# Eight-core transformer-block kernel: GpSimd's eight-bit weight additions in 48 pieces of 256 columns in place of 24 of 512, with a new instruction order on every engine

## What was changed

`w_put_on` and `w_take_off` work on 256 columns in place of 512, so that each of the three weights takes 8 pieces for each pass in place of 4. The waits that count pieces go by `W_PARTS` and follow. Beside that the calls of GpSimd, TensorE, ScalarE and VectorE stand in a new order. The two table calls of ScalarE with numbers 3 and 0, which stood at the start, stand near and at the end of its list. In the diff two stretches of VectorE's list are left out.

```diff
@@ -228,7 +228,8 @@
         DOWN_BANK = (0, 2)
         HIDDEN_BANK = ((3, 7), (4, 1))
         D_BANKS = ((5, 6, 7, 0), (1, 2, 5, 6))
-        W_PARTS = HC * D // 512
+        PIECE = 256
+        W_PARTS = HC * D // PIECE
         D_PARTS = (0, 6, HC)
         T_RANGE = range(TILES)
         block = st.enter_context(nc.Block())
@@ -310,12 +311,12 @@
 
             def w_put_on(w, h):
 
-                part = slice(h * 512, (h + 1) * 512)
+                part = slice(h * PIECE, (h + 1) * PIECE)
                 G.tensor_tensor(raw8[:, w, part], raw8[:, w, part], magic[w][:, part], ALU.add)._wait_ge(E["w_mag"], w + 1).then_inc(E["w_add"], 1)
 
             def w_take_off(w, h):
 
-                part = slice(h * 512, (h + 1) * 512)
+                part = slice(h * PIECE, (h + 1) * PIECE)
                 G.tensor_tensor(w8[:, w, part], raw8[:, w, part], magic[w][:, part], ALU.subtract)._wait_ge(E["w_add"], W_PARTS * w + h + 1).then_inc(E["w_8"], 1)
 
             def b_weigh(t):
@@ -349,51 +350,75 @@
             root(0, "a")
             root(1, "a")
             w_put_on(0, 0)
+            w_put_on(0, 1)
             w_take_off(0, 0)
-            rates()
-            w_put_on(0, 1)
-            a_bias(0)
+            w_take_off(0, 1)
             w_put_on(0, 2)
-            w_take_off(0, 1)
             w_put_on(0, 3)
             w_take_off(0, 2)
+            w_put_on(0, 4)
+            w_put_on(0, 5)
+            w_put_on(0, 6)
+            w_put_on(0, 7)
+            w_take_off(0, 3)
+            w_take_off(0, 4)
+            a_bias(0)
+            rates()
+            w_take_off(0, 5)
+            a_bias(1)
             w_put_on(1, 0)
             w_put_on(1, 1)
-            w_take_off(0, 3)
+            w_take_off(0, 6)
+            root(0, "b")
             w_put_on(1, 2)
-            a_bias(1)
-            root(0, "b")
             w_put_on(1, 3)
-            root(1, "b")
+            w_take_off(0, 7)
             w_take_off(1, 0)
             w_take_off(1, 1)
+            root(1, "b")
+            w_take_off(1, 2)
+            w_put_on(1, 4)
+            w_put_on(1, 5)
+            w_take_off(1, 3)
             b_weigh(0)
+            b_mean_square(0, 0)
+            w_take_off(1, 4)
+            b_mean_square(0, 1)
+            w_take_off(1, 5)
+            w_put_on(1, 6)
+            b_rms(0)
+            w_take_off(1, 6)
+            keeps()
+            b_mean_square(1, 0)
+            b_weigh(1)
+            b_mean_square(1, 1)
+            b_down_scale(0)
+            b_rms(1)
+            w_put_on(1, 7)
             w_put_on(2, 0)
-            b_mean_square(0, 0)
-            b_mean_square(0, 1)
-            b_rms(0)
-            b_weigh(1)
-            b_down_scale(0)
-            b_mean_square(1, 0)
-            w_take_off(1, 2)
-            b_mean_square(1, 1)
-            b_rms(1)
+            w_take_off(1, 7)
+            b_down_scale(1)
+            root(0, "c")
             w_put_on(2, 1)
-            root(0, "c")
-            b_down_scale(1)
-            w_take_off(1, 3)
+            w_put_on(2, 2)
             w_take_off(2, 0)
-            keeps()
+            w_put_on(2, 3)
+            w_take_off(2, 1)
+            w_put_on(2, 4)
+            c_values_now(0)
             root(1, "c")
-            c_values_now(0)
-            w_put_on(2, 2)
-            w_take_off(2, 1)
             c_values_now(1)
             w_take_off(2, 2)
-            w_put_on(2, 3)
             root(0, "d")
+            root(1, "d")
             w_take_off(2, 3)
-            root(1, "d")
+            w_put_on(2, 5)
+            w_take_off(2, 4)
+            w_put_on(2, 6)
+            w_take_off(2, 5)
+            w_put_on(2, 7)
+            w_take_off(2, 6)
+            w_take_off(2, 7)
 
         @block.tensor
         def _(pe):
@@ -660,33 +685,33 @@
             a_turn_x(0)
             a_keys_values(0)
             a_keys_values(1)
+            a_turn_keys(0)
+            a_queries(0)
             a_turn_x(1)
-            a_queries(0)
-            a_turn_keys(0)
+            a_turn_keys(1)
             a_queries(1)
-            a_turn_keys(1)
             a_turn_queries(0)
             a_turn_queries(1)
             a_scores(0, 0)
             a_scores(0, 1)
             a_scores(1, 0)
             a_scores(1, 1)
+            w_add_rows(0)
             a_turn_maxima(0)
-            w_add_rows(0)
             a_scores_by_key(0, 0)
+            a_turn_maxima(1)
             a_scores_by_key(0, 1)
             w_add_rows(1)
-            a_turn_maxima(1)
+            a_scores_by_key(1, 0)
             a_weigh_values(0, 0)
             a_weigh_values(0, 1)
-            a_scores_by_key(1, 0)
             a_weigh_values(0, 2)
             a_weigh_values(0, 3)
             a_scores_by_key(1, 1)
             a_turn_heads(0)
             a_weigh_values(1, 0)
+            a_weigh_values(1, 1)
             w_add_rows(2)
-            a_weigh_values(1, 1)
             a_output(0)
             a_weigh_values(1, 2)
             a_weigh_values(1, 3)
@@ -703,8 +728,8 @@
             b_down(0)
             b_turn_hidden(1, 0)
             b_turn_hidden(1, 1)
+            c_turn(0)
             b_down(1)
-            c_turn(0)
             c_turn(1)
             c_turn_back(0)
             d_turn(0)
@@ -848,57 +873,55 @@
             def d_out(t):
                 A.copy(d_o[:, t, :], bank[3 + t][:, 0:D])._wait_ge(E["d_dn"], t + 1).then_inc(E["d_o"], 1)
 
+            a_take_x(0)
             load_table(2, ACT.Exp)
-            load_table(3, ACT.Gelu_apprx_tanh)
-            a_take_x(0)
-            load_table(0, ACT.Exp)
             a_take_values(0)
+            a_take_keys(0)
             a_take_values(1)
+            a_take_keys(1)
             a_take_x(1)
-            a_take_keys(0)
-            a_take_keys(1)
             a_take_queries(0)
             a_take_keys_turned(0)
+            a_take_keys_turned(1)
             a_take_queries(1)
-            a_take_keys_turned(1)
             a_take_queries_turned(0)
             w_add_columns(0, "ld_g")
             w_add_columns(1, "ld_u")
+            w_round(0, 0)
             a_exp(0, 0)
             a_exp(0, 1)
-            w_add_columns(2, "ld_d")
+            w_round(0, 1)
             a_exp(0, 2)
             a_exp(0, 3)
-            w_round(0, 0)
             w_signs(0, 0)
             a_exp(1, 0)
+            w_add_columns(2, "ld_d")
             a_exp(1, 1)
-            w_round(0, 1)
             a_exp(1, 2)
             a_take_heads(0)
             a_exp(1, 3)
             w_round(1, 0)
-            w_keep()
             w_round(1, 1)
+            w_signs(0, 1)
             w_round(2, 0)
-            w_signs(0, 1)
+            w_round(2, 1)
             a_take_heads(1)
             w_signs(1, 0)
+            b_take(0)
             w_signs(1, 1)
-            w_signs(2, 0)
-            b_take(0)
             b_silu(0, 0)
             b_silu(0, 1)
-            w_round(2, 1)
+            w_signs(2, 0)
+            b_take(1)
             b_squares(0, 0)
-            b_take(1)
             b_squares(0, 1)
             b_silu(1, 0)
+            b_silu(1, 1)
+            w_keep()
+            b_squares(1, 0)
             w_signs(2, 1)
-            b_silu(1, 1)
-            b_squares(1, 0)
+            b_take_hidden(0, 0)
             b_squares(1, 1)
-            b_take_hidden(0, 0)
             b_take_hidden(0, 1)
             b_take_hidden(1, 0)
             b_take_hidden(1, 1)
@@ -910,14 +933,16 @@
             d_gelu(0, 0)
             d_gelu(0, 1)
             d_gelu(0, 2)
+            d_take(1)
+            load_table(3, ACT.Gelu_apprx_tanh)
             d_gelu(0, 3)
-            d_take(1)
             d_gelu(1, 0)
             d_gelu(1, 1)
             d_gelu(1, 2)
             d_gelu(1, 3)
             d_out(0)
             d_out(1)
+            load_table(0, ACT.Exp)
 
         @block.vector
         def _(dve):
@@ -1157,119 +1182,119 @@
 
             statistics(0, "a", "ld_x0")
             mean_and_variance(0, "a")
-            variance(0, "a")
             a_centre(0)
+            a_keys_low(0)
+            a_values_low(0)
             statistics(1, "a", "ld_x1")
             mean_and_variance(1, "a")
+            a_keys_low(1)
+            a_centre(1)
+            variance(0, "a")
             variance(1, "a")
-            a_centre(1)
-            a_keys_low(0)
-            a_keys_low(1)
-            a_values_low(0)
+            masks()
             a_values_low(1)
             a_queries_low(0)
             a_queries_low(1)
-            masks()
+            w_powers(0)
             a_take_queries_turned(1)
-            w_powers(0)
+            w_constants(0)
             a_maxima(0, 0)
             a_maxima(0, 1)
             a_maxima(0, 2)
             a_maxima(0, 3)
             a_maxima(1, 0)
+            w_mean(0)
             a_spread_maxima(0)
-            w_constants(0)
             a_maxima(1, 1)
             a_maxima(1, 2)
             a_maxima(1, 3)
```

(84 more changed lines are left out.)

## The program it belongs to

```python
x = x + xattn(layernorm(x), ctx)      # a: 32 heads, 8 key/value groups, causal softmax
x = x + ffn0(layernorm(x))            # b: silu(gate)*up, RMS norm, down; all three weights ternary,
                                      #    the activations rounded to 8 bits
x = x + wkv(w, u, layernorm(x), ctx)  # c: recurrence over the 64 rows, one channel per partition
x = x + ffn1(layernorm(x))            # d: gelu(gate)*up, down, with operands cast to float8 e4m3

def weight_quant(w):                  # b
    s = 1.0 / jnp.clip(jnp.mean(jnp.abs(w)), EPS, None)
    return jnp.clip(jnp.round(w * s), -1.0, 1.0) / s
def _qdot(x, w):                      # d
    return jnp.dot(x.astype(E4M3), w.astype(E4M3), preferred_element_type=BF16)
```

## Where the time went without the edit

| what | value |
|---|---|
| median of 3 runs | 97.51 us (96.92 to 97.73) |
| the profiled execution's own time | 97.13 us |
| span of its slowest core (core 1) | 95.6 us |
| spans of all cores | 93.2 to 95.6 us |
| granted TensorE clock, mean of core 1 | 0.821 |
| busy: VectorE | 74.3 us (78%) |
| busy: TensorE, products | 63.7 us (67%) |
| busy: GpSimd | 53.5 us (56%) |
| busy: ScalarE | 51.6 us (54%) |
| chain that ended last, by engine | VectorE 36%, TensorE 21%, DMA 18%, ScalarE 10% |

### Profiler output for the unedited kernel

One profiled execution on the slowest core, in us unless ns is written; L12 is line 12 of the kernel. 1 busy time (PEld: TensorE's weight loads), 2 busy tenths in 40 slices (PEclk: granted clock), 3 DMA queues, 4 the chain that ended last, 5 costly groups with the idle time before them and its releaser, 6 DMA issues.

```text
span 95.6 us, 1548 instructions; the slowest of 8 cores (93.2 to 95.6 us)
## 1 busy us (share of the span) xinstructions
PE 63.7 (67%) x490; PEld 36.7 (38%) x490; DVE 74.3 (78%) x168; ACT 51.6 (54%) x92; POOL 53.5 (56%) x70
## 2 busy tenths in 40 slices
PE   2949968869837259099693938979360802897950
PEld 1319743334513156046240405345120302777520
DVE  0404559999699999997669888956999998579961
ACT  0795691779999192536899874048003000855310
POOL 6512000036899999987099899796593955200000
PEclk9999999995555555555999998599999995559999
DMA  1879999999998000000000000000000000000003
GB/s 19 232 192 292 305 309 339 350 355 301 322 319 326 24 0 0 0 0 0 0 0 0 7 3 0 0 0 0 0 0 0 0 0 0 7 0 3 0 0 109
DMA packets 2746, 9.12 MB, mean 95 GB/s; under 512 B 433, under 2 KB 1330, under 8 KB 1970
## 3 DMA queue, kind: packets, MB, share of 16 engines
q1 hardware_dynamic: 2304, 8.82, 29.0%
q10 hardware_dynamic: 434, 0.20, 0.7%
HBM read 8.75 MB, written 0.26 MB: 94 GB/s over the span
## 4 chain that ended last, share of the span: by engine, by line
DVE 36%; PE 21%; DMA 18%; ACT 10%; issue 7%; SPq 4%; POOL 1%; POOLq 0%
DMA raw<-in_w_down 18%; DVE soft L992 8%; PE bank L408 8%; DVE w_const L1020 4%; PE bank L643 4%; DVE late L1118 4%; PE bank L601 3%; DVE late L1096 2%; ACT tern L788 2%; DVE late L1106 2%; PE bank L580 2%; DVE w_const L1024 1%; ACT soft L807 1%; DVE soft L1150 1%; ACT b_hqT L818 1%
## 5 line engine op out<-in xcount | busy, mean ns | idle before, releaser
L408 PE MATMUL bank<-zeros 128*128 128x512 bf16 x70 | 21.9, 460 | 1.8 <-POOL half L269 1.8
L314 POOL TENSOR_TENSOR raw<-raw,q 128x512 f32<-128x512 f32 x4 | 5.5, 1379 | 11.6 <-DVE q L1024 11.6
L408 PEld LDWEIGHTS bank<-zeros 128*128 128x128 bf16 x70 | 7.7, 114 | 10.5 <-issue 6.4
L314 POOL TENSOR_TENSOR raw<-raw,w_const 128x512 f32<-128x512 f32 x8 | 11.6, 1448 | 0.0
L992 DVE TENSOR_TENSOR soft<-soft 128x512 f16<-128x512 f32 x8 | 9.8, 1267 | 0.9 <-ACT soft L780 0.9
L319 POOL TENSOR_TENSOR w<-raw,w_const 128x512 bf16<-128x512 f32 x8 | 10.1, 1273 | 0.1
L795 ACT ACTIVATE raw<-raw,winv 128x1024 f32<-128x1024 f32 x6 | 6.9, 1148 | 2.8 <-DVE winv L1013 2.8
L788 ACT ACTIVATE tern<-raw 128x2048 bf16<-128x2048 f32 x3 | 5.7, 1912 | 3.3 <-DMA raw<-in_w_gate 2.1
L525 PE MATMUL bank<-vbd,soft 128*128 128x18 bf16 x96 | 3.8, 176 | 5.5 <-DVE soft L992 5.4
L319 POOL TENSOR_TENSOR w<-raw,q 128x512 bf16<-128x512 f32 x4 | 7.0, 1753 | 0.1
L643 PE MATMUL bank<-d_xT,w 128*128 128x128 fp8e4 x64 | 5.5, 264 | 0.9 <-ACT d_xT L842 0.9
(11 more groups left out here) (156 smaller groups left out, 163.7 us busy)
## 6 DMA issues: line engine op xcount, KB each, us to landing
raw<-in_w_gating SPq DMA_DIRECT2D x2, 1024.0 KB, 15.0
raw<-in_w_gate SPq DMA_DIRECT2D x1, 1024.0 KB, 12.3
raw<-in_w_up SPq DMA_DIRECT2D x1, 1024.0 KB, 15.0
raw<-in_w_down SPq DMA_DIRECT2D x1, 1024.0 KB, 17.4
raw<-in_w_linear SPq DMA_DIRECT2D x1, 1024.0 KB, 23.5
lnw<-in_ln_w SPq DMA_DIRECT2D x1, 512.0 KB, 24.2
tail<-in_w_tail SPq DMA_DIRECT2D x1, 418.0 KB, 17.9
cb<-in_consts_b SPq DMA_DIRECT2D x1, 384.0 KB, 6.5
```

Of the source, the lines that this page charges most:

```text
L314: G.tensor_tensor(raw8[:, w, part], raw8[:, w, part], magic[w][:, part], ALU.add)._wait_ge(E["w_mag"], w + 1).then_inc(E["w_add"], 1)
L408: mm(bank[at][:], zeros[:, 0:P], zeros[:], start=True, stop=True)
```

## Forecast, written ahead of the run

VectorE was taken to bound most of the kernel, with chains from engine to engine at the joints between blocks. The sum was 97.5 - 0.5 - 1.0 - 1.0 + 1.0 + 0.5 = 96.5 us, range 94.8 to 98.6.

## On the chip

Faster: a run takes 3.5% less time than it did.

The changed kernel takes 94.01 us (median; 93.14 to 94.36), the kernel before 97.25 us in the same comparison: a ratio of 0.965 (95% interval 0.957 to 0.973). That is faster by 3.5%, where 1% was forecast. Some executions are some per cent longer, with the cores of one die at a lower granted clock; the ratios leave such executions out, and as the profiles of four of the experiments (a part of the order alone, the two with the pieces taken out, and all lists new but GpSimd's) are of such ones, only durations, waits and medians over the eight cores are read from them.

What follows compares the result with a forecast made beforehand.

Steps and rivals of the forecast that it cites:

- The attention: Block a: third column sum no longer between two exponentials, one VectorE constant moved behind the attention; 0.5 us net gained.
- More GpSimd work: Whole kernel: 48 pieces of 256 columns take 32 us in place of 28, slowing VectorE beside them; 0.5 us lost.
- The turn of tile 0 ahead of the down product of tile 1: From block b to c: tile 0's turn no longer waits behind that product, which took 1.10 us; 1.0 us gained.
- The recurrence: Scans slowed beside GpSimd; with one small piece left between the recurrence's last part and block d's root, 1.0 us gained.
- The late pieces: Block d: eight pieces follow the last root, running to about 89 us beside VectorE's last bfloat16 steps; 1.0 us lost.

Runs made afterwards that it cites:

- a part of the order alone: Kernel before with VectorE's second-weight constant behind the last low part and GpSimd's second weight after the first weight and block b's first root: 99.02 us, ratio 1.012.

## Review

### Why the prediction was wrong

The forecast was 96.5 us; the kernel took 94.0. The direction was right, the size was not.

**The main cause.** The rounding of block d's weights, which GpSimd does in pieces, held the other engines up, and in the changed kernel it does so far less. With each piece cut to one column and all waits kept, the kernel before took 0.921 of its time (89.01 us), so the pieces cost it about 7.7 us. In the changed kernel the same cut gives 90.95 us, a ratio to the kernel before of 0.941 in place of 0.965, so there they cost about 2.4 us. The change takes off some 5.3 us of what the pieces cost, and pays 1.9 us for it, since without the pieces the new order is slower than the old one (90.95 against 89.01 us). These terms add up to the measured 3.4 us by the way they are made; the sum is a division of the gain and no check of it.

What is seen in the traces is VectorE: it was busy 74.3 us in the kernel before, 66.9 in the changed one and 64.1 in the kernel before without the pieces. GpSimd's work now lies less beside the eight low parts of the attention weights (`a_low`: what a 16-bit copy of a weight leaves out, 128x512, one VectorE operation each). From the first exponential to the last low part GpSimd was busy 9.3 us in place of 16.2, and a low part took 814 ns in place of 1267 on the slowest core (844 and 1166 as medians of the cores). How much of the 7.7 us came by VectorE's longer operations, how much by small steps that stood behind pieces and how much by TensorE's clock (0.82 granted before, 0.86 without the pieces) was not separated.

**The attention: forecast 0.5 us gained, measured 3.4.** This is the step that failed. It was costed by which waits vanish (a sum of columns between two exponentials, a constant moved). The stage from the first exponential to the last low part shrank by 6.3 us, from 17.9 to 11.6, while the first exponential came 2.9 us later. Of the 3.4 us net the shorter low parts and `w_powers` make up 3.5 by themselves. The prediction had the slowing of VectorE beside GpSimd in its hand, from a scan that took 1.65 us in place of 0.69, and applied it only to the recurrence. The low parts of the attention have two inputs in SBUF just as the scans, and the trace of the kernel before shows them at two speeds, two in 1.59 us and three in 4.07:

```profile
22.69 1.59 DVE L992 TENSOR_TENSOR soft<-soft 128x512 f16<-128x512 f32 x2
...
32.81 4.07 DVE L992 TENSOR_TENSOR soft<-soft 128x512 f16<-128x512 f32 x3
```

**More GpSimd work: forecast 0.5 us lost.** The size of a piece alone was right: 0.67 us for 256 columns was estimated, and 0.67 was measured. The step from there was not. The pieces were to take 32 us in place of 28, and beside VectorE they took longer than alone: 33.9 us for the 24 large ones before and 34.6 for the 48 small ones in the changed kernel, only 0.7 more (medians of the cores; with the size changed alone 38.9). And the slowing was taken to grow with GpSimd's total busy time; that did grow, by 2.1 us, while VectorE's busy time fell by 7.4 us. What counts is beside which VectorE operations the pieces run and how long one piece is: with the old order and pieces of 256 in place of 512 columns a low part took 942 ns in place of 1267, although GpSimd was busy longer (57.2 us in place of 53.5).

Beside pieces each of the two engines waits for the other in turn. In the kernel before a low part of 1.64 us ended at 35.31 us, a piece of 1.60 at 36.33 and the next low part, of 1.65, at 36.88, where a low part alone takes 0.64 us and a piece 1.16. With pieces of 256 columns in the old order both took 1.12 to 1.16 us there.

In the Trainium skill, the page SBUF — State Buffer, section "Who interferes with whom", says that VectorE and GpSimd share one pair of ports as an exclusive lock, and that a VectorE operation with two inputs in SBUF contends with a GpSimd operation that reads SBUF; of VectorE's modes that use both ports it says that whoever issues first has the pair for the whole instruction. If that holds for the low parts too, the time lost is a wait for the rest of a running piece, and a shorter piece shortens it. The traces agree: the two engines end in turn, and a low part takes 942 ns beside short pieces, 1267 beside long ones.

**The turn of tile 0 ahead of the down product of tile 1: forecast 1.0 us gained, measured nothing in its stage.** The turn did go ahead, at 62.59 us against 62.87 for the product, and from the sum of tile 0 to the first key of block c the time fell by 1.2 us, about as forecast. But the way from the last low part to that key took 24.9 us before and after, since from the first turn of the hidden values to the sum of tile 0 it now takes 4.2 us in place of 2.3. Two steps that the prediction left out stand there. ScalarE has a sum of squares between two copies, and VectorE has to do a reduction of tile 1 first, which waits 2.1 us for GpSimd's product `b_hw`; this stands in GpSimd's new list behind two steps of the recurrence (`keep`, 2.05 us). With GpSimd's new list alone that way took 3.5 us, with all lists new but GpSimd's 3.4. With the pieces cut to one column in the changed kernel it still took 4.4, so it is the order and not the pieces. The wait on the slowest core of the changed kernel:

```profile
53.78 2.05 POOL L306 TENSOR_SCALAR keep<-keep,wkeep 128x128 f32<-128x128 f32 x2
...
56.26 1.26 POOL L325 TENSOR_TENSOR b_hw<-b_h,lnw 128x512 f32<-128x512 f32 x1
```

```profile
57.56 1.22 DVE L1089 TENSOR_REDUCE bs<-b_hw 128x1 f32<-128x1024 f32 x1 [2.12 <-POOL b_hw L325]
```

**The recurrence: forecast 1.0 us gained, measured 1.1.** From the first key to the first turn of block d the time fell from 14.6 to 13.5 us, and the four scans together from 4.8 to 3.0 us. This step was right in its cause as well.

**The late pieces: forecast 1.0 us lost, measured 0.9.** The last stage grew from 12.9 to 13.9 us. The number agrees, the cause is open: with the pieces cut to one column the last stage was also longer in the new order, 13.0 against 12.4 us, so most of the 0.9 us may be the order. The last piece ended at 85.3 us, ahead of the first down product of block d at 86.7, and so did not hold it. With pieces of 512 columns again the last stage took 15.5 us, but then a quarter more columns were left behind the last root, and how much of that is the size is not shown.

**Size or order.** The ratios are to the kernel before. With pieces of 512 columns put back and the new order kept, the kernel took 95.47 us (0.976); with the size alone 97.7 us (1.000). With GpSimd's new list and size alone it took 98.05 us (1.011), with all lists new but GpSimd's 99.79 us (1.029). So the smaller piece is worth about 1.1% with the new order, hardly clear of the intervals, and nothing with the old one: there the first root of block b stood behind the pieces, and VectorE waited 5.1 us for it. And a single VectorE operation of 0.7 us, the constant that lets GpSimd start on the second weight, put back ahead of the last low parts, gave 97.98 us (1.001). At most 2.7 us of that loss can be tied to the move by its profile; the rest is open.

### What to carry to other kernels

Before costing a new order by the waits that it removes, look for VectorE operations with two SBUF inputs, or wide 16-bit ones, whose mean duration is well above their shortest, and ask whether GpSimd runs beside them. Here GpSimd was on 1% of the chain that ended last, and still its pieces cost about 7.7 us of 97. GpSimd work that can wait belongs beside VectorE's reads of the banks or its small steps, in pieces short enough for the steps behind them; what releases the GpSimd work (here one constant) is the handle that sets when it runs. Lists that fit one another can lose when one is changed alone: here the two parts lost 1.1% and 2.9% by themselves and gained 3.5% together, so they should be costed together and not one by one.

### What the runs showed of the hardware

GpSimd is held by VectorE as well as the other way round. A GpSimd operation on 2 columns took 0.22 us in the kernel before and 1.72 us in the changed one, where VectorE was at the end of a low part and then at a `w_powers` that itself ran at full speed (1.21 us) and ended at 32.44 us, just ahead of the GpSimd operation (32.48). First the line of before, then GpSimd's and VectorE's of after:

```profile
24.38 0.22 POOL L296 TENSOR_SCALAR wmore<-tail 128x2 f32<-128x2 f32 x1
```

```profile
30.76 1.72 POOL L297 TENSOR_SCALAR wmore<-tail 128x2 f32<-128x2 f32 x1
```

```profile
28.90 2.41 DVE L1017 TENSOR_TENSOR soft<-soft 128x512 f16<-128x512 f32 x3
31.23 1.21 DVE L1045 TENSOR_SCALAR w_const<-raw 128x2048 uint16<-128x2048 uint16 x1
```

Small GpSimd steps beside the low parts are thus a cheap neighbour for VectorE: three low parts there took 2.41 us, as fast as the three in the kernel before without its pieces (2.42 us), where beside pieces of 512 columns three took 4.07 us.
